# ALiBi attention stage: four score banks, one output bank, and projections moved into the loop

### What does this kernel compute?

```python
x = x + 0.5 * _L0_ffn_ref(_layernorm(x), ...)     # six layers of local attention and GEGLU
x = x + _L0_attn_ref(_layernorm(x), W_qkv, b_qkv, W_proj, b_proj)
x = x + 0.5 * _L0_ffn_ref(_layernorm(x), ...)     # six layers again
...
def _L0_attn_ref(x, W_qkv, b_qkv, W_proj, b_proj):      # x: (4, 512, 128), 16 heads of 8
    q, k, v = jnp.split(x @ W_qkv + b_qkv, 3, axis=-1)
    alibi = jnp.minimum(idx[None, :] - idx[:, None], 0)
    scores = jnp.einsum('bhtd,bhsd->bhts', q, k) / math.sqrt(D) + slopes[:, None, None] * alibi
    y = jnp.einsum('bhts,bhsd->bhtd', jax.nn.softmax(scores, axis=-1), v)
    return y.transpose(0, 2, 1, 3).reshape(B, T, C) @ W_proj + b_proj
```

### What was edited?

The score matmuls of four units go out together, every second step, into four banks; A and M are the only other banks beside T. Projections 1, 2 and 3 stand at steps 1, 2 and 3 of the loop (before: 2 and 3 at steps 1 and 3). The addition of the bias to v and the completion of `xw` move behind the first reductions. The copies of the first eight units are all VectorE's. The output accumulates in a single bank, and the output projection goes into M.

```diff
-    PROJECT_AT = {1: 2, 3: 3}
+    PROJECT_AT = {1: 1, 2: 2, 3: 3}
+    SS = 4
...
-        S = [ps("psS0"), ps("psS1")]
+        S = [ps(f"psS{n}") for n in range(SS)]
         T = [ps("psT0"), ps("psT1")]
-        A = [ps("psA0"), ps("psA1")]
-        M, N = ps("psM"), ps("psN")
-        QK = [N, M]
+        A, M = ps("psA"), ps("psM")
+        QK = [A, M]
...
-            return "DVE" if u % 2 == 0 else "ACT"
+            return "DVE" if u % 2 == 0 or u < 8 else "ACT"
...
 # VectorE: these stood before the loop
+                if j == 0:
+                    dve.wait_ge(v_ps, 1)
+                    dve.wait_ge(v_filled, 1)
+                    nc.vector.tensor_tensor(
+                        v[:, :, :, 0:D2], T[0][:, :].rearrange("p (t h d) -> p t h d", h=H2, d=D2),
+                        bv[:].rearrange("p (h d) -> p h d", d=D2).unsqueeze(1).broadcast_to([P, TPS, H2, D2]),
+                        ALU.add).then_inc(v_ready, 1)
+                if j == 2:
+                    dve.wait_ge(xw_ready, 1)
+                    nc.vector.scalar_tensor_tensor(out=xw[:], in0=x[:, 0:WT, :], scalar=pick[:, 0:1], in1=xw[:],
+                                                   op0=ALU.mult, op1=ALU.add).then_inc(xw_half, 1)
...
 # TensorE
-            pe.wait_ge(v_ready, 1)
             for j in range(STEPS):
                 if j in PROJECT_AT:
                     project(PROJECT_AT[j])
-                if j < PAIRS_ALL:
-                    for k in (2 * j, 2 * j + 1):
-                        qt, hd = k // H2, k % H2
-                        c, r = hd // 4, 32 * (hd % 4)
-                        need(pe, sc_ready, k - 1)
-                        if qt == 0 and hd % 4 == 0:
-                            pe.wait_ge(qk_ready, 2 * c + 2)
-                        nc.tensor.matmul(S[k % 2][:, :], qkT[r:r + 32, 1, c, P * qt:P * (qt + 1)],
+                if j % 2 == 0 and j < PAIRS_ALL:
+                    qt, c = divmod(j // 2, GR)
+                    need(pe, sc_ready, 2 * j)
+                    if qt == 0:
+                        pe.wait_ge(qk_ready, 2 * c + 2)
+                    for n in range(SS):
+                        r = 32 * n
+                        nc.tensor.matmul(S[n][:, :], qkT[r:r + 32, 1, c, P * qt:P * (qt + 1)],
                                          qkT[r:r + 32, 0, c, :], start=True, stop=True).then_inc(s_ps, 1)
...
                     if c == 0:
-                        need(pe, oT_ready, qt - 1)
+                        need(pe, oT_ready, qt)
...
                     pe.wait_ge(oT_ready, qt + 1)
-                    need(pe, onT_ready, qt)
+                    need(pe, x_done, qt)
...
                     pe.wait_ge(onT_ready, qt + 1)
-                    need(pe, x_done, qt)
-                    nc.tensor.matmul(N[:, 0:C], onT[:], wp[:], start=True, stop=True).then_inc(y_ps, 1)
+                    nc.tensor.matmul(M[:, 0:C], onT[:], wp[:], start=True, stop=True).then_inc(y_ps, 1)
```

More of the change, by code:

```diff
@@ L1009, in copier, with transposed @@
         def copier(u):
-            return "DVE" if u % 2 == 0 else "ACT"
+            return "DVE" if u % 2 == 0 or u < 8 else "ACT"
+        def transposed(j, engine):
+            u = 2 * (j - LAG_T)
+            return [n for n in (u, u + 1) if 0 <= n < units and copier(n) == engine]
         def tail(j, lag):
@@ L1039, in _ @@
             act.wait_ge(zT_ps, 1)
-            nc.scalar.activation(zT[:], N[:, :], ACT.Copy).then_inc(zT_ready, 1)
+            nc.scalar.activation(zT[:], A[:, :], ACT.Copy).then_inc(zT_ready, 1)
             act.wait_ge(bias_ready, 1)
@@ L1064, in _ @@
                                              scale=-1.0).then_inc(exp_ready, 1)
-                if 0 <= j - LAG_T < PAIRS_ALL:
-                    u = 2 * (j - LAG_T) + 1
+                for u in transposed(j, "ACT"):
                     act.wait_ge(pT_ps, u + 1)
@@ L1073, in _ @@
                     need(act, oN_ps, qt)
-                    nc.scalar.activation(oT[:], A[qt % 2][:, :], ACT.Copy).then_inc(oT_ready, 1)
+                    nc.scalar.activation(oT[:], A[:, :], ACT.Copy).then_inc(oT_ready, 1)
                 qt = tail(j, LAG_ONT)
@@ L1105, in _ @@
                     project(c)
[L1106 to L1114, removed]
             dve.wait_ge(dist_loaded, 16)
@@ L1124, in _ @@
                         off = (WT - 1 - qt) * P
-                        nc.vector.tensor_tensor_reduce(sc[:, k % SL_S, :], S[k % 2][:, :], dist[:, off:off + NT],
+                        nc.vector.tensor_tensor_reduce(sc[:, k % SL_S, :], S[k % SS][:, :], dist[:, off:off + NT],
                                                        -slopes[hd], HUGE, ALU.add, ALU.min, nm[:, k:k + 1]
                                                        ).then_inc(sc_ready, 1)
-                if 0 <= j - LAG_T < PAIRS_ALL:
-                    u = 2 * (j - LAG_T)
+                if j == 0:
[9 more added lines that the diff above has]
+                                                   op0=ALU.mult, op1=ALU.add).then_inc(xw_half, 1)
+                for u in transposed(j, "DVE"):
                     dve.wait_ge(pT_ps, u + 1)
@@ L1144, in _ @@
                     dve.wait_ge(y_ps, qt + 1)
-                    nc.vector.tensor_tensor(xw[:, qt, :], xw[:, qt, :], N[:, 0:C], ALU.add).then_inc(x_done, 1)
+                    if qt == 0:
+                        dve.wait_ge(xw_half, 2)
+                    nc.vector.tensor_tensor(xw[:, qt, :], xw[:, qt, :], M[:, 0:C], ALU.add).then_inc(x_done, 1)
         @block.tensor
@@ L1157, in _ @@
                 pe.wait_ge(ln["h_ready"], t + 1)
-                last = nc.tensor.transpose(N[:, P * t:P * (t + 1)], h[:, t, :], ident)
+                last = nc.tensor.transpose(A[:, P * t:P * (t + 1)], h[:, t, :], ident)
             last.then_inc(zT_ps, 1)
@@ L1193, in _ @@
                         pe.wait_ge(exp_ready, u + 1)
+                        if u == 0:
+                            pe.wait_ge(v_ready, 1)
                         wait_copied(pe, u - 2)
@@ L1203, in _ @@
                     wait_copied(pe, 4 * p + 3)
+                    if p == 0:
+                        pe.wait_ge(full_ready, 2 * GR)
                     if c == 0:
-                        need(pe, oT_ready, qt - 1)
+                        need(pe, oT_ready, qt)
                     for a in range(TPS):
@@ L1208, in _ @@
                             u = 4 * p + n
-                            last = nc.tensor.matmul(A[qt % 2][32 * n:32 * n + 32, P * c:P * (c + 1)], v[:, a, 4 * c + n, :],
+                            last = nc.tensor.matmul(A[32 * n:32 * n + 32, P * c:P * (c + 1)], v[:, a, 4 * c + n, :],
                                                     prT[:, u % SL, P * a:P * (a + 1)],
```

### What does the profiler show before the change?

The page is one execution under the profiler, slowest core; times in us unless marked ns, Lnnn a source line. Parts: engine busy times, 40 slices in busy tenths (PEclk is TensorE's granted clock), DMA queues, the critical chain, the costliest instruction groups (busy, mean ns, idle before and its releaser), DMA issues. The chain is left out here.

```text
span 994.1 us, 29038 instructions; the slowest of 8 cores (981.8 to 994.1 us)
## 1 busy us (share of the span) xinstructions
PE 902.0 (91%) x9821; PEld 709.8 (71%) x9821; DVE 863.7 (87%) x3357; ACT 822.1 (83%) x2557; POOL 624.2 (63%) x742
## 2 busy tenths in 40 slices
PE   2799999999999999999769956699999999999985
PEld 1578878878878878878545634577787778777874
DVE  5899999999999999998456757599999999999971
ACT  2589999999999999999546744489999999999882
POOL 3677777777777777765310007478787778776640
PEclk9799999999999999999878987799999999999995
DMA  7332233233243233232000016322434225221110
GB/s 198 95 92 50 59 86 92 55 98 83 50 100 86 49 94 92 49 77 50 1 16 1 2 22 167 90 67 55 100 98 102 52 63 139 55 55 48 46 31 6
DMA packets 52684, 68.86 MB, mean 69 GB/s; under 512 B 16829, under 2 KB 37178, under 8 KB 52538
## 3 DMA queue, kind: packets, MB, share of 16 engines
q1 hardware_dynamic: 52538, 67.01, 26.6%
HBM read 35.34 MB, written 0.20 MB: 36 GB/s over the span
## 5 line engine op out<-in xcount | busy, mean ns | idle before, releaser
L639 ACT ACTIVATE f_pr<-f_pr,f_mn 128x96 f32<-128x96 f32 x672 | 243.0, 366 | 1.7 <-DVE f_mn L744 0.6
L550 POOL TENSOR_TENSOR f_qk<-f_qk,f_swap 128x512 f32<-128x512 f32 x168 | 220.4, 1317 | 29.3 <-DVE f_swap L711 28.8
L560 POOL TENSOR_TENSOR f_pr<-f_pr,f_rden 128x384 f32<-128x384 f32 x168 | 138.7, 826 | 105.4 <-DVE f_rden L755 105.0
L744 DVE CUSTOM_DVE_ANT_0 f_pr<-f_psS,mask,f_norms 128x96 f32<-128x96 f32 x672 | 177.1, 308 | 12.7 <-PE f_psS L844 11.5
L824 PE MATMUL f_psQ<-w_high,f_xs_high 128*128 128x512 f32 x252 | 126.5, 502 | 28.6 <-DVE f_swap L711 15.6
L844 PE MATMUL f_psS<-f_kT,f_qT 64*64 64x96 f32 x2688 | 142.0, 257 | 2.0 <-DVE f_mn L744 1.8
L639 ACT ACTIVATION_READ_ACCUMULATOR f_pr<-f_pr,f_mn 128x1 f32 x672 | 128.8, 192 | 0.0
L844 PEld LDWEIGHTS f_psS<-f_kT,f_qT 64*64 64x64 f32 x2688 | 94.3, 133 | 47.2 <-issue 23.7
L711 DVE TENSOR_TENSOR f_swap<-f_psQ,f_tabs 128x256 f32<-128x256 f32 x336 | 124.3, 409 | 0.0
L865 PEld LDWEIGHTS f_psO<-f_prT,f_v_half 96*64 96x64 f32 x2688 | 91.5, 139 | 40.2 <-issue 28.9
L865 PE MATMUL f_psO<-f_prT,f_v_half 96*64 96x64 f32 x2688 | 111.4, 229 | 8.2 <-DMA f_v_half<-f_v 7.3
(11 more groups left out here) (132 smaller groups left out, 1852.9 us busy)
## 6 DMA issues: line engine op xcount, KB each, us to landing
f_v_half<-f_v SPq DMA_DIRECT2D x42, 384.0 KB, 4.8
f_v_half<-f_v SPq DMA_DIRECT2D x42, 256.0 KB, 3.8
f_wstage<-in_L_ffn_Wqkv SPq DMA_DIRECT2D x24, 384.0 KB, 5.7
f_wstage<-in_L_ffn_Wqkv SPq DMA_DIRECT2D x15, 512.0 KB, 6.6
f_wo<-in_L_ffn_Wo SPq DMA_DIRECT2D x12, 512.0 KB, 6.6
f_w<-in_L_ffn_W SPq DMA_DIRECT2D x12, 341.0 KB
f_v_half<-f_v SPq DMA_DIRECT2D x30, 128.0 KB, 2.6
f_qk<-in_L_ffn_Wqkv SPq DMA_DIRECT2D x6, 256.0 KB, 8.9
```

The lines of the kernel that those rows point to most:

```text
L550: nc.gpsimd.tensor_tensor(chunk, chunk, swap[:, k % 2, :], ALU.add).then_inc(rot_ready, 1)
L560: nc.gpsimd.tensor_tensor(group, group, rden[:, 4 * k:4 * k + 4].unsqueeze(2).broadcast_to([P, 4, KEYS]), ALU.mult).then_inc(p_ready, 1)
L639: last = nc.scalar.activation(pr[:, hd, :], pr[:, hd, :], ACT.Exp, scale=-1.0, bias=mn[:, hd:hd + 1], accum_out=row_sum[:, hd:hd + 1])
L744: last = nc.vector.tensor_tensor_reduce(pr[:, hd, :], S[k % 2][:, hh * KEYS:(hh + 1) * KEYS], const["mask"][:, int(t == 0), :], norms[:, t ...
```

### How fast was the old version?

| | |
|---|---|
| time, median of 3 (lowest to highest) | 991.69 us (990.18 to 992.26) |
| the profiled execution's own time | 996.28 us |
| its span, slowest core (core 2) | 994.1 us |
| span of the other cores | 981.8 to 988.6 us |
| granted TensorE clock of core 2, mean | 0.950 |
| ALiBi stage on core 2 | from 498.33 us, last normalisation at 587.70 us |
| busy in 533 to 548 us: PE, DVE, ACT | 14.38, 11.33, 10.90 of 15.00 us |
| granted clock in 498-513, 513-533, 533-548 us | 0.64, 0.74, 1.00 |

### What did the forecast say?

The prediction took a two-bank handshake between TensorE and VectorE to bound the ALiBi stage, with no engine full. Savings of 5.9 us (from head 12) plus 5 (start) minus 0.4 (output bank) gave 10.5, so 981.2 us, range 977.5 to 986.5.

### Did it help?

Change in run time: -0.81%.

The kernel after takes 985.18 us (median of 6 runs, 982.59 to 1042.5), the kernel before 993.73 us (median of the 6 runs with it). The ratio is 0.9919 with a 95% interval of 0.9903 to 0.9936: 8.0 us faster on 991.69. The interval, unlike the highest times, leaves out the executions in which one half of the chip ran at a lower clock.

What follows compares the result with a forecast made beforehand.

Steps and rivals of the forecast that it cites:

- The step on the cause: Steady ALiBi loop: two score banks force TensorE back mid-transposes, in lockstep with VectorE; four banks let four score matmuls go once.
- The period itself: Steady ALiBi loop: four heads fall from 4.79 us to near 3.85, a little above VectorE's own 3.73.
- The first reduction: Start of the ALiBi stage: the first score reduction comes near 510.0 us instead of 513.68.
- Each step with a projection: Start of the ALiBi loop: a step containing a projection costs 4.91 us; three bring head 6 to 524.8 us.
- the start: ALiBi stage up to head 12: head 12 starts near 532.7 us instead of 538.28; 5 us saved, allowing for slower PE start.
- the rest before: ALiBi stage from head 12 on, nine groups of four: 42.4 us before, 36.5 us after, so 5.9 us saved.
- The output tails: Two output tails in the ALiBi stage from head 12 on: 1.8 us in total, beside nine groups at 3.85 us.
- the single output bank: ALiBi loop: one output bank may hold up the next group by some tenths of a microsecond, twice; 0.4 us lost.
- The new start gives part of its gain back: ALiBi stage start: first reduction moves from 513.68 to near 510.0 us, head 12 from 538.28 to near 532.7.
- The group of heads 8 to 11: ALiBi loop before head 12: four copies instead of two on VectorE make this group about 4.9 us long.
- The strongest way to the other side: ALiBi loop: scores waiting for the fourth reduction stall TensorE, period stays 4.8 us, ending near 994 us; slower given 0.03.

### Why was the prediction right in its direction and total, and where its steps failed?

The prediction was 981.2 us, 10.5 us saved, with a range of 977.5 to 986.5. The measured ratio of 0.9919 (0.9903 to 0.9936) is 8.0 us.

**The main cause of the gain is TensorE's order in the steady loop: the scores of two further heads now stand ahead of the products with v, and go out in the same visit as the scores of the first two.** Four heads take 3.77 to 3.86 us instead of 4.80. With this part of the change alone (projections, additions and copies as before) the ALiBi stage took 84.6 us against 91.2, which is 6.6 of the 8.1 us that the whole change saves there. With the new start alone (projections 1 to 3 inside the loop, the additions to v and xw behind the first reductions, the first eight copies on VectorE) it took 89.3 us.

**The step on the cause was half wrong.** The prediction blamed the two score banks, a handshake in which TensorE must come back whenever a bank is freed. With four banks and the scores still issued in pairs at every step, the period was 4.80 us, as with two banks and two output banks, and the loop took 43.5 us, as with the new start alone. What set the period of 4.80 us is one closed chain of waits through TensorE and VectorE: scores, two reductions, the copy that frees the transposes' bank, transposes, products with v, scores. Moving one pair ahead of the products in the four-bank kernel took the loop (from head 12's reduction to the last one) from 43.5 to 41.2 us on the six cores that kept the full clock; putting both pairs into one visit, as the change does, took it to 38.6 us; four score matmuls on four row groups span 0.51 us where two span 0.50, so the second visit, 0.43 us of TensorE's time, is saved. With two banks the same move brought the period only to 4.36 us, since the scores go out as banks come free and span 0.90 us. The four banks are what lets the scores be issued early and together; without the new order they give nothing.

**The period itself was right**: four heads were forecast at 3.85 us from VectorE's own 3.73 us, and took 3.77 to 3.86. VectorE's copy does cover the time until the new scores arrive. This step rests on VectorE's work alone, so it did not suffer from the wrong account of the banks.

**The first reduction** was forecast near 510.0 us, 11.6 us after the start of the stage; it came at 11.73. Each step with a projection cost 4.91 us, as forecast.

**The heads were miscounted, which cancels in the sum.** The reductions at 533.49 and 538.28 us of the kernel before, taken for those of heads 8 and 12, are those of heads 10 and 14; head 12's is at 535.32. After, head 12 came 34.3 us into the stage, where it was forecast (532.7 - 498.4 = 34.3), but before it had come at 36.9 already: the start gives 2.6 us, where 5 were credited to it. By the same mistake the rest before, up to the end of VectorE's last copy at 580.7, was taken for 42.4 us instead of 45.4. What the one term has too much the other has too little, since both meet at the same row, and no part of the miss of the total comes from it.

**The output tails were sized too small, and this is the miss of 2.4 us** (8.1 us saved in the stage against 10.5 forecast). The term was 1.8 us for the tails and 0.4 for the single output bank, beside nine groups at 3.85: 36.9 us from head 12's reduction to the end of VectorE's last copy. Measured are 39.9 us. Nine groups at 3.8 are 34.2, so the tails cost 5.7 us instead of 2.2. A group with a tail takes 5.38 us against 3.8 without, and the one behind it 4.99; in the kernel before they took 5.45 and 5.22 against 4.80. VectorE must wait 1.08 us for TensorE's transposes of the output and, one group later, 0.97 us for the output projection. Before, it waited 1.23 and 1.05 us there, but in place of the 1.06 us that it waited in every group. So the rest came out 3.0 us longer than forecast; 0.6 us that the forecast had kept back at the start, for a slower TensorE, were not needed, which leaves 2.4. The single output bank showed no wait: the next tile's first products start 1.19 us behind the transposes with and without it.

**The new start gives part of its gain back, as forecast, but on most cores more than forecast.** The first reduction came 3.6 us earlier, head 12 only 2.6 us. The group of heads 8 to 11, with four copies on VectorE, was forecast at 4.9 us. It took 4.83 to 4.96 us on three cores and 5.78 to 5.87 on five. On core 0 (4.83) the granted clock from 526 to 530 us was 0.82, on core 3 (5.78) it was 0.50, the lower of TensorE's two levels (1.2 GHz), and VectorE waited 0.86 us for the transposes there. How much the copies on VectorE give or cost was not tried by itself; with the projections as before and the copies alternating the same group took 4.9 to 5.3 us.

The strongest way to the other side, that waiting for the last of four reductions would stall TensorE and the period stay at 4.8 us, did not come: in the steady groups TensorE's next scores start 0.2 us behind that reduction.

### What carries over to other kernels?

When no engine is full in a software pipeline, write down the loop of waits whose durations add up to the period, with every instruction that only program order puts into it; then issue what the starving engine waits for ahead of work that nobody waits for yet. Here more buffers helped only where they let that order change: with four score banks in the old order the loop took 43.5 us, as with two banks and the same start, and in the new order 38.6. Before moving an instruction forward, look up when its last input is ready (0.84 us of new idle time undid one such move), and recount the small serial parts, tails and starts, at the new period: waits that cost nothing beside a gap cost their full length once the gap is closed.

### What did the runs show of the hardware?

Four score matmuls of 32 rows by 512 columns on four row groups and into four banks span 0.51 us, two span 0.50, and one lasts 0.49 to 0.50 us.

The granted clock fell inside a loop that was running steadily. With the products ahead of the transposes, TensorE was busy for 8.31 of 10 us at the full clock and idle for some 0.84 us in every turn. Then in every core of that kernel the clock went to 0.50 and back to 1.00, three times in a row on six cores and twice on two, and four heads took 6.88 us meanwhile instead of 5.26. The windows of core 3 with that order (columns: stretch, length, busy time of PE, PEld, DVE, ACT, POOL, granted clock, DMA share, GB/s):

```profile
545.00:555.00 10.00, 8.31 (x104) 5.96 (x102) 7.11 (x21) 7.79 (x13) 0.00 (x0) 1.00 0.01 3
564.00:567.00 3.00, 3.00 (x37) 2.61 (x28) 0.44 (x3) 0.78 (x2) 0.00 (x0) 0.50 0.02 5
567.50:570.00 2.50, 2.14 (x12) 1.22 (x10) 2.23 (x6) 1.94 (x4) 0.00 (x0) 1.00 0.00 0
571.00:573.50 2.50, 2.50 (x34) 2.12 (x27) 0.01 (x1) 0.66 (x2) 0.00 (x0) 0.50 0.00 0
574.50:577.00 2.50, 2.00 (x12) 1.22 (x10) 2.35 (x6) 1.93 (x4) 0.00 (x0) 1.00 0.00 0
577.50:580.00 2.50, 2.50 (x36) 2.12 (x29) 0.28 (x2) 1.40 (x3) 0.00 (x0) 0.50 0.02 7
```

and the same pieces of work in its timeline in the second low stretch, 1.93 us for the products instead of 1.08 and 1.84 for the transposes instead of 1.09:

```profile
570.47 1.93 PE L1201 MATMUL al_psA<-al_prT,al_v 128*32 128x128 f32 x32 [0.83 <-ACT al_prT L1069]
...
572.33 1.84 PE L1210 MATMUL al_psT<-eye,al_pr 128*128 128x128 f32 x8
```

The kernel before, with a busy time of 14.38 of 15 us (533 to 548 us, core 2), and the kernel after, with 14.48 (core 3), kept the full clock through the rest of the loop. In the kernel with four banks and the second pair ahead of the products, two of the eight cores had one group of 6.58 us where the others had 5.42, and their last four heads took 1.2 us longer too; on one of them, core 4, the granted clock was 0.51 from 552 to 555 us and 0.50 from 572.5 to 575.5. The Trainium skill, "TensorE: Matmul & The Clock Gate", section "A second HAM failure mode: psum-queue depth-cycling", tells of a kernel whose short idle times between groups of matmuls make the clock go back and forth; the trace agrees, with a clock that went back and forth behind idle times of about 0.84 us in every turn. What exactly triggers it was not isolated.
